# Query and key projections three pairs ahead, one query remainder earlier on VectorE, and half rows stored by the first stage

## The chip, the core and the metric

The kernel runs on one core of a Trainium2 chip. The metric is device time in microseconds, the median of the runs of the same program. Five engines matter: TensorE (PE in the profile, with PEld for its weight loads), VectorE (DVE), ScalarE (ACT), GpSimd (POOL) and SyncE (SP), which here issues nearly all DMAs.

## What is computed

For 16 sequences of 512 tokens with 256 channels, in float32:

```
xn  = layernorm(x)
h   = layernorm(xn) * ln_scale + ln_bias
q,k = rope(h @ w_down_q.T @ w_up_q.T), rope(h @ w_down_kv.T @ w_up_k.T)   # 16 heads of 64
v   = h @ w_down_kv.T @ w_up_v.T
a   = softmax(q @ k.T / 8) @ v @ w_out.T + xn
f   = mixture of 8 experts on xn: each expert takes exactly 1024 of the 8192 tokens
out = x + a + f
```

The order of the experts' tokens comes from an exact choice of the 1024 best scores for each expert in turn (the routing), which is done in small steps beside the attention.

## The kernel before

There are three stages, one after the other.

**First stage** (`layer_norm_stage`). Four groups of four sequences. VectorE takes the statistics of x, GpSimd makes scale and offset from them in ten small dependent steps (`ln_rows`), VectorE writes the twice normalised rows z into the left half of the buffer `zb` (L147), and ScalarE writes the "base" of the result, x plus its layer norm, as one scale and one offset for each token, into the right half (L204). SyncE waits for both halves of a sequence (L96 and L98) before it loads the next group's x over the same buffer, and then stores whole rows of 512 values to a scratch tensor (L103). TensorE and ScalarE make the routing scores.

**Attention stage** (`attention_stage`). The 16 sequences are taken one after the other, each in eight pairs of heads. The body of the loop treats an even and an odd sequence; the last two stand unrolled behind it. Every engine runs its own list of work, written out by hand, and waits on semaphores. g counts pairs over all sequences, p is the pair's place in its sequence.

The exact float32 product is made of two float32r parts: a rounded part (ScalarE, `rounded`) and a remainder (`k_rest` on VectorE for both heads, `q_rest` on GpSimd for the first head and on VectorE for the second). A pair's way is: `project` on TensorE (three matmuls into the one PSUM bank `xb`, called at_mixed), `rotate` on VectorE (L940, reads the bank and writes two products into `rot`), `cross` on SyncE (two DMAs that swap odd and even partitions), `sum_k` and `sum_q` on GpSimd (L1056, L1050), `rounded` on ScalarE (L727, L730), the remainders (L924, L929, L1043), `stack` on SyncE (DMAs that build the operands), the row maxima of the scores (`maxima` on TensorE, L546, in four parts j=0..3, and `reduce` on VectorE, L933, for each part), the scores (L564, L565), the exponentials (ScalarE, L737), the product with v (`times_v`, L575), the row sums (`denominators` L587, `den_rows` L948, `den_merged` L594, `reciprocals` L952, L954) and `normalise` (L961).

In the turn of pair p, TensorE issues in this order: maxima(0) of pair p+1, project k of pair p+2, scores(0), maxima(1), scores(1), project q of pair p+2, scores(2), maxima(2), den_merged of p-1, scores(3), a small count for the routing, maxima(3), three parts of times_v, the transposed maxima, the denominators, the last part of times_v. The maxima have one buffer, so maxima(j) waits for reduce(j-1). The bank `xb` is used by projections, denominators and counts in turn, and each use waits until the one before is read.

VectorE issues in the same turn: a routing step, den_rows of p-1, k_rest of p+1 (second head), reduce(0), rotate k, reduce(1), rotate q, reciprocals and normalise of p-1, reduce(2), the count, q_rest of p+1 (second head), reduce(3), k_rest of p+2 (first head), a routing step. GpSimd issues: q_rest of p+1 (first head), sum_k of p+2, sum_q of p+2, and behind them, in the turn of p=4, the remainder of the next sequence's h (L1038, at_hs) and in the turn of p=5 that of its latents (L1038, at_cl). TensorE makes the transposes of the next sequence at the end of the scores of p=4 and its latents there in p=5. `sum_k` waits for both k_rest of the pair before, `sum_q` for both q_rest of the pair before, since `kr` and `qr` are single buffers; `rotate` of a pair waits for the sum of the pair before, since `rot` is single too.

After the eighth pair TensorE makes the output projection, VectorE adds the base, which SyncE has loaded back from the scratch rows in p=5 (L463), and SyncE stores the result.

**Expert stage** (`ffn_stage`). It gathers the rows, runs the experts and scatters. Nothing in it is changed.

## Time and profile before

| what | us |
|---|---|
| median of three runs | 3257.17 (3253.25 to 3263.53) |
| the profiled execution: its own time | 3254.68 |
| the profiled execution: span from first to last instruction | 3252.8 |
| first stage, until the attention stage's first load | 140.1 |
| TensorE busy | 2807.8 (86%) |
| VectorE busy | 2105.6 (65%) |
| ScalarE busy | 1174.9 (36%) |
| GpSimd busy | 871.4 (27%) |
| mean granted TensorE clock | 0.914 of full speed |

The attention stage runs from 140 to about 2826 us. A busy engine is one that executes; a matmul at half the clock counts as busy all the same, so the granted clock has to be read beside the busy share. In a row of the timeline the number in brackets is how long the engine had been idle before the instruction, and behind it stands what ended that.

### The profile page before, as it was taken

The numbers are of one execution on the slowest core, as the hardware profiler recorded it, in microseconds if no ns is written. First come the engines' busy times: TensorE is split into PE (matmuls) and PEld (weight loads), VectorE is DVE, ScalarE is ACT, GpSimd is POOL, SyncE is SP. The second block draws the span as 40 slices with busy tenths as digits, with TensorE's granted clock in tenths as the row PEclk, the third lists the DMA queues.
The fourth block names the chain that finished last, engine by engine and source line by source line (L and its number), as shares of the span: only waits on it lengthen the run. The fifth ranks groups of instructions, "written<-read, shape, count | busy, mean of one in ns | idle before, by whom it ended". The sixth has DMA issues, their size and how long they took to land. (4 is left out here: it accounts for less than half of the span.)

```text
span 3252.8 us, 43436 instructions
## 1 busy us (share of the span) xinstructions
PE 2807.8 (86%) x12978; PEld 1713.7 (53%) x12978; DVE 2105.6 (65%) x3174; ACT 1174.9 (36%) x1575; POOL 871.4 (27%) x657
## 2 busy tenths in 40 slices
PE   3579988998889888988898889888988887599998
PEld 1244545554545455545454545454545453388887
DVE  4468675867586758675867586758675545256665
ACT  3434343434343434343434343434343322133332
POOL 2122221212121212121213121312132433234433
PEclk8779999999999999999999999999999888799999
DMA  6322221222122212222222222222223322232431
GB/s 221 141 65 69 59 69 56 68 59 67 57 69 59 66 57 69 59 66 58 68 59 66 60 66 60 65 60 66 62 62 59 55 50 49 60 117 92 126 114 39
DMA packets 161957, 234.92 MB, mean 72 GB/s; under 512 B 34096, under 2 KB 79152, under 8 KB 161712
## 3 DMA queue, kind: packets, MB, share of 16 engines
q1 hardware_dynamic: 151344, 206.80, 22.2%
q0 software_dynamic: 10368, 25.21, 2.4%
q8 instruction: 110, 1.80, 0.2%
q14 instruction: 135, 1.11, 0.1%
HBM read 63.59 MB, written 33.59 MB: 30 GB/s over the span
## 5 line engine op out<-in xcount | busy, mean ns | idle before, releaser
L737 ACT ACTIVATE at_probs<-at_ring 128x1024 f32<-128x1024 f32 x512 | 525.4, 1026 | 777.9 <-PE at_ring L565 777.8
L933 DVE TENSOR_REDUCE at_mx<-at_maxima 128x2 f32<-128x1024 f32 x512 | 624.0, 1219 | 166.0 <-PE at_maxima L546 161.7
L575 PE MATMUL at_out<-at_probs,at_V 128*64 128x512 f32 x2048 | 624.9, 742 | 0.8 <-DVE at_oT L961 0.8
L546 PE MATMUL at_maxima<-at_kA,at_qC 128*128 128x512 f32 x1024 | 374.5, 449 | 210.7 <-DVE at_mx L933 171.7
L1056 POOL TENSOR_TENSOR at_kr<-at_rot,at_crossed 128x512 f32<-128x512 f32 x128 | 164.2, 1283 | 1308.1 <-DMA at_crossed<-at_rot 1308.1
L564 PE MATMUL at_ring<-at_qC,at_kA 128*128 128x512 f32 x1024 | 437.6, 427 | 27.1 <-issue 27.1
L565 PE MATMUL at_ring<-at_qD,at_kB 65*128 65x512 f32 x1024 | 423.6, 414 | 0.0
L546 PEld LDWEIGHTS at_maxima<-at_kA,at_qC 128*128 128x128 f32 x1024 | 181.0, 200 | 365.9 <-DVE at_mx L933 204.2
L575 PEld LDWEIGHTS at_out<-at_probs,at_V 128*64 128x64 f32 x2048 | 153.3, 166 | 396.4 <-issue 388.2
L940 DVE TENSOR_TENSOR at_rot<-at_mixed,at_turns 128x1024 f32<-128x1024 f32 x256 | 313.5, 1225 | 56.8 <-PE at_mixed L487 42.7
L924 DVE TENSOR_TENSOR at_kA<-at_kr,at_kA 64x512 fp32r<-64x512 f32 x256 | 204.8, 800 | 195.3 <-ACT at_kA L730 187.8
L727 ACT CAST at_qC<-at_qr 64x512 fp32r<-64x512 f32 x256 | 157.7, 616 | 417.3 <-POOL at_qr L1050 414.2
L1050 POOL TENSOR_TENSOR at_qr<-at_rot,at_crossed 128x512 f32<-128x512 f32 x128 | 162.0, 1266 | 346.2 <-DVE at_qD L929 295.3
L587 PE MATMUL at_mixed<-at_probs,ones 128*32 128x512 f32 x2048 | 246.2, 598 | 9.2 <-DVE at_rt_work L857 9.2
L564 PEld LDWEIGHTS at_ring<-at_qC,at_kA 128*128 128x128 f32 x1024 | 207.7, 203 | 77.3 <-issue 32.2
L1043 POOL TENSOR_TENSOR at_qD<-at_qr,at_qC 64x512 fp32r<-64x512 f32 x128 | 212.1, 1657 | 107.7 <-ACT at_kA L730 107.5
L565 PEld LDWEIGHTS at_ring<-at_qD,at_kB 65*128 65x128 f32 x1024 | 207.7, 203 | 43.4
L615 PE MATMUL at_maxima<-at_wo,at_oT 128*128 128x256 f32 x1024 | 228.9, 382 | 0.0
L615 PEld LDWEIGHTS at_maxima<-at_wo,at_oT 128*128 128x128 f32 x1024 | 192.0, 190 | 37.8 <-issue 13.0
L1274 PE MATMUL ff_ps_o<-ff_w,ff_hh 128*128 128x256 f32 x1536 | 201.8, 283 | 9.3 <-DVE ff_hh L1365 9.3
L1274 PEld LDWEIGHTS ff_ps_o<-ff_w,ff_hh 128*128 128x128 f32 x1536 | 197.5, 188 | 20.5 <-DVE ff_hh L1365 12.0
L948 DVE STREAM_TRANSPOSE at_rec<-at_mixed 128x512 f32<-128x512 f32 x128 | 91.8, 717 | 136.9 <-PE at_mixed L587 124.7
(163 smaller groups left out, 3479.4 us busy)
## 6 DMA issues: line engine op xcount, KB each, us to landing
at_crossed<-at_rot SPq DMA_DIRECT2D x512, 128.0 KB, 2.0
at_qC<-at_qC SPq DMA_DIRECT2D x256, 128.0 KB, 2.2
at_kB<-at_kA SPq DMA_DIRECT2D x256, 128.0 KB, 2.4
rows_scratch<-ln_zb SPq DMA_DIRECT2D x16, 1024.0 KB, 8.5
at_zr<-rows_scratch SPq DMA_DIRECT2D x32, 512.0 KB, 3.5
ff_raw<-in_w SPq DMA_DIRECT2D x16, 1024.0 KB, 8.0
ln_x<-in_x SPq DMA_DIRECT2D x16, 512.0 KB, 3.8
rows_scratch<-at_zr SPq DMA_DIRECT2D x16, 512.0 KB, 3.3
```

Of the source, the lines that this page charges most:

```text
L546: last = T.matmul(mb[:, i], qC[:, par, head, q * P:(q + 1) * P], kA[:, par, head], start=True, stop=True)
L564: T.matmul(slot[:, head], kA[:, par, head, keys], qC[:, par, head], start=True, stop=False)
L565: last = T.matmul(slot[:, head], kB[0:DH + 1, par, head, keys], qD[0:DH + 1, par, head], start=False, stop=True)
L575: last = T.matmul(po[head * DH:(head + 1) * DH], V[:, kt, h * DH:(h + 1) * DH], probs[:, p % 2, kt, head], start=(kt == 0), stop=(kt == TQ ...
L587: last = T.matmul(xb[r:r + 32], t["ones"][:, 0:32], probs[:, p % 2, 2 * half + j, head], start=(half == 0), stop=(half == TQ // 2 - 1))
L615: last = T.matmul(mb[:, q // 2, (q % 2) * D:(q % 2 + 1) * D], oT[:, p, q * P:(q + 1) * P], wo[:, p], start=(p == 0 and q % 2 == 0), stop=( ...
L737: A.activation(probs[:, p % 2, kt], ring[ring_local(b, "S", p, kt) % 2][:], ACT.Exp, scale=SCALE).then_inc(ring_read, 1)
L924: V_.tensor_tensor(kA[o, par, head], kr[s], kA[s, par, head].bitcast(F32), ALU.subtract).then_inc(alo_ready, 1)
L933: V_.tensor_reduce(mx[:, 2 * j:2 * j + 2], mb[:], AX.X, ALU.max, negate=True).then_inc(m_read, 1)
L940: V_.tensor_tensor(rot[:, 0 if what == "q" else 1], xb[:].unsqueeze(1).broadcast_to([P, 2, S]), turns[:], ALU.mult).then_inc(x_read, 1)
L1043: G.tensor_tensor(qD[0:DH, p % 2, 0], qr[0:DH], qC[0:DH, p % 2, 0].bitcast(F32), ALU.subtract).then_inc(qlo_ready, 1)
L1274: last = T.matmul(acc(q), xx, ww, start=(f == 0 and m == 0 and q % 2 == 0), stop=(f == NF - 1 and m == 2), skip_group_check=True)
```

## The change

- First stage: `zb` holds z alone and the stores write the left half of each scratch row (half the bytes). ScalarE's base activations are gone, and with them SyncE's wait for them. VectorE copies the scales and offsets of the base of each group (128 x 32 values) into a table `base_rows` that stays until the attention stage.
- Attention stage, residual: in p=5 SyncE loads x itself instead of the base; in p=2 VectorE copies the sequence's eight columns out of the table; in p=6, behind `rounded`, ScalarE applies scale and offset in place (four activations of 128 x 256); VectorE's final add waits for these.
- Attention stage, lookahead: project, rotate and cross of pair p+3 stand where those of p+2 stood. The sums, the rounding, the remainders and the stacking of p+2 stay where they were. Pair 2 of the first sequence is projected, rotated and crossed ahead of the loop. The next sequence's transposes move from p=4 to p=3, its latents from p=5 to p=4, and the two remainders of GpSimd with them.
- VectorE's q_rest of p+1 moves from its place behind reduce(2) and the count to the place between reduce(0) and rotate k.
- The routing's scratch tile shrinks from 10 rows to 7; three of its rows move to another tile. The instructions are the same.

```diff
 layer_norm_stage
-        zb = sb("ln_zb", [P, GB, TQ, 2 * D])
+        zb = sb("ln_zb", [P, GB, TQ, D])
...
                     sp.wait_ge(sem["z_ready"], GB * i + k + 1)
                     sp.sem_inc(sem["passed"], 1)
-                    sp.wait_ge(sem["base_ready"], GB * i + k + 1)
-                    sp.sem_inc(sem["passed"], 1)
                     if not last:
                         load(i + 1, k)
...
-                    sp.dma_start(t["rows_by_seq"][GB * i + k], zb[:, k]).then_inc(sem[f"stored{k}"], 16)
+                    sp.dma_start(t["rows_by_seq"][GB * i + k][:, :, 0:D], zb[:, k]).then_inc(sem[f"stored{k}"], 16)
...
                 dve.wait_ge(sem["rows_ready"], i + 1)
+                nc.vector.tensor_copy(t["base_rows"][:, :, bass.ds(GB * TQ * i, GB * TQ)],
+                                      rows[:, 1:3].rearrange("p w g t -> p w (g t)")).then_inc(sem["base_ready"], 1)
 scalar
-                        act.wait_ge(sem[f"stored{j}"], 16 * i + 16)
-                        for q in range(TQ):
-                            last = nc.scalar.activation(zb[:, j, q, D:2 * D], x[:, j, q], ACT.Identity,
-                                                        bias=rows[:, 2, j, q:q + 1], scale=rows[:, 1, j, q:q + 1])
-                        last.then_inc(sem["base_ready"], 1)
 attention_stage
+        AHEAD = 3
+        Z_AT, C_AT = PAIRS - AHEAD - 2, PAIRS - AHEAD - 1
 sync
-                    if not last or p + 2 < PAIRS:
+                    if not last or p + AHEAD < PAIRS:
                         for what in ("k", "q"):
-                            cross(x_at(xs, (what, p + 2)), what, g + 2)
+                            cross(x_at(xs, (what, p + AHEAD)), what, g + AHEAD)
...
-                        sp.dma_start(zr[:], t["rows_by_seq"][b][:, :, D:2 * D]).then_inc(res_loaded, 16)
+                        sp.dma_start(zr[:], t["x"][b].rearrange("(t p) d -> p t d", p=P)).then_inc(res_loaded, 16)
 tensor
                         if ahead:
-                            project(x_at(xs, (what, p + 2)), what, p + 2, b + (p + 2) // PAIRS)
+                            project(x_at(xs, (what, p + AHEAD)), what, p + AHEAD, b + (p + AHEAD) // PAIRS)
...
-                    if p == 4 and not last:
+                    if p == Z_AT and not last:
                         transpose_z(b + 1, ring_at(b, "z"))
-                    if p == 5 and not last:
+                    if p == C_AT and not last:
                         latents(b + 1, ring_at(b, "c"))
...
+            for j, what in enumerate(("k", "q")):
+                project(4 + j, what, 2, 0)
             each_pair(pe, body)
 scalar
+            def residual(b):
+                act.wait_ge(base_taken, b + 1)
+                act.wait_ge(res_loaded, 16 * b + 16)
+                for q in range(TQ):
+                    last = A.activation(zr[:, q], zr[:, q], ACT.Identity, bias=base[:, 1, q:q + 1], scale=base[:, 0, q:q + 1])
+                last.then_inc(base_ready, 1)
...
+                    if p == 6:
+                        residual(b)
 vector
                         if ahead:
-                            rotate(x_at(xs, (what, p + 2)), what, g + 2)
+                            rotate(x_at(xs, (what, p + AHEAD)), what, g + AHEAD)
...
+                    if p == 2:
+                        dve.wait_ge(base_ready, b + BASE0)
+                        V_.tensor_copy(base[:], t["base_rows"][:, :, bass.ds(TQ * b, TQ)]).then_inc(base_taken, 1)
                     route_first(i, xs, last_two, PAIRS * odd + p)
                     if p:
                         den_rows(xs, g - 1, p - 1)
                     if nxt:
                         k_rest(g + 1, p + 1, 1)
                     red(0)
+                    if nxt:
+                        q_rest(g + 1, p + 1)
                     turn("k")
                     red(1)
                     turn("q")
...
                     if ("total", p) in X[xs[1]]:
                         take_total(xs, p)
-                    if nxt:
-                        q_rest(g + 1, p + 1)
                     red(3)
-                    if ahead:
+                    if after:
                         k_rest(g + 2, p + 2, 0)
...
-                dve.wait_ge(res_loaded, 16 * b + 16)
+                dve.wait_ge(base_ready, b + 1 + BASE0)
 gpsimd
-                    if p == 4 and not last:
+                    if p == Z_AT and not last:
                         rest(hs[:, 1], h32[:], hs[:, 0], hhi_ready, b + 2, hlo_ready)
-                    if p == 5 and not last:
+                    if p == C_AT and not last:
                         rest(cl[:, 1], h32[:], cl[:, 0], chi_ready, b + 2, clo_ready)
```

## Rows read from the trace of the kernel before

**Rows 1.** Waits over the whole span: engine, line, releaser, total us, times, longest.

```profile
ACT at_qC L727 <- POOL at_qr L1050: 414.2, 128, 12.3
...
PE at_maxima L546 <- DVE at_mx L933: 171.7, 115, 1.9
...
PE at_mixed L485 <- DVE at_rec L948: 22.9, 15, 2.2
```

**Rows 2.** Timeline of one ordinary pair: start us, duration us, engine, line, operands, idle before.

```profile
1038.95 1.23 DVE L933 TENSOR_REDUCE at_mx<-at_maxima 128x2 f32<-128x1024 f32 x1 [0.22 <-PE at_maxima L546]
1040.21 1.23 DVE L940 TENSOR_TENSOR at_rot<-at_mixed,at_turns 128x1024 f32<-128x1024 f32 x1
...
1042.68 1.23 DVE L940 TENSOR_TENSOR at_rot<-at_mixed,at_turns 128x1024 f32<-128x1024 f32 x1
...
1047.35 0.69 DVE L929 TENSOR_TENSOR at_qD<-at_qr,at_qC 64x512 fp32r<-64x512 f32 x1
```

**Rows 3.** The same pair on TensorE, and maxima(3) of the turn with the transposes.

```profile
1041.79 0.39 PE L485 MATMUL at_mixed<-at_cl,at_wq 128*128 128x512 f32 x1
...
1043.96 0.40 PE L594 MATMUL at_mixed<-at_rec,merge 128*128 128x16 f32 x2
...
1047.30 0.73 PE L546 MATMUL at_maxima<-at_kA,at_qC 128*128 128x512 f32 x2 [1.80 <-DVE at_mx L933]
...
1246.33 0.73 PE L546 MATMUL at_maxima<-at_kA,at_qC 128*128 128x512 f32 x2 [0.92 <-DVE at_mx L933]
```

**Rows 4.** The same stretch on GpSimd, and ScalarE's first exponential of the turn after.

```profile
1048.21 1.27 POOL L1050 TENSOR_TENSOR at_qr<-at_rot,at_crossed 128x512 f32<-128x512 f32 x1 [2.55 <-DVE at_qD L929]
...
1057.85 1.03 ACT L737 ACTIVATE at_probs<-at_ring 128x1024 f32<-128x1024 f32 x1 [3.67 <-PE at_ring L565]
```

**Rows 5.** Two turns by window: from:to us, busy us of each engine, granted clock, DMA.

```profile
1220.00:1237.20 17.20, 15.40 (x69) 7.86 (x67) 14.14 (x22) 6.63 (x9) 4.31 (x3) 0.90 0.22 62
1237.20:1252.80 15.60, 14.68 (x78) 8.32 (x76) 12.80 (x20) 7.88 (x11) 2.54 (x2) 1.00 0.25 68
```

**Rows 6.** Timeline of the turn behind the transposes (p=5), and the start of p=6.

```profile
1254.22 2.40 POOL L1038 TENSOR_TENSOR at_hs<-at_h,at_hs 128x1024 fp32r<-128x1024 f32 x1 [5.72 <-ACT at_hs L702]
...
1255.46 1.22 DVE L940 TENSOR_TENSOR at_rot<-at_mixed,at_turns 128x1024 f32<-128x1024 f32 x1
...
1256.57 1.28 POOL L1043 TENSOR_TENSOR at_qD<-at_qr,at_qC 64x512 fp32r<-64x512 f32 x1
...
1259.16 0.40 PE L594 MATMUL at_mixed<-at_rec,merge 128*128 128x16 f32 x2
...
1263.37 0.71 PE L546 MATMUL at_maxima<-at_kA,at_qC 128*128 128x512 f32 x2
...
1270.80 2.34 POOL L1038 TENSOR_TENSOR at_cl<-at_h,at_cl 128x1024 fp32r<-128x1024 f32 x1 [4.94 <-ACT at_cl L711]
...
1270.97 2.72 DVE L924 TENSOR_TENSOR at_kA<-at_kr,at_kA 64x512 fp32r<-64x512 f32 x1
```

**Rows 7.** Timeline of the first stage and its end.

```profile
28.15 5.26 DVE L147 TENSOR_SCALAR ln_zb<-ln_x,ln_mv,ln_rows 128x256 f32<-128x256 f32 x16 [9.96 <-POOL ln_rows L194]
...
37.97 2.07 ACT L204 ACTIVATE ln_zb<-ln_x,ln_rows 128x256 f32<-128x256 f32 x4
...
44.13 1.41 DVE L119 BATCH_NORM_STATS2 ln_stats<-ln_x 128x6 f32<-128x256 f32 x4 [2.06 <-DMA ln_x<-in_x]
...
56.99 5.26 DVE L147 TENSOR_SCALAR ln_zb<-ln_x,ln_mv,ln_rows 128x256 f32<-128x256 f32 x16 [0.44 <-POOL ln_rows L194]
...
133.84 0.19 DVE L161 COPY scores<-ln_ps_t 128x32 f32<-128x32 f32 x1 [0.47 <-PE ln_ps_t L247]
140.10 0.39 SPq L407 DMA_DIRECT2D at_zr<-rows_scratch  x1
```

**Rows 8.** SyncE's own waits between 20 and 141 us.

```profile
...
SPq L98 <- ACT ln_zb L204: 29.6, 15, 3.2
SPq L111 <- DMA rows_scratch<-ln_zb: 9.1, 2, 6.4
```

More of the change, by code:

```diff
@@ L293, in attention_stage @@
         mx = sb("mx", [P, MROWS])
+        base = sb("base", [P, 2, TQ])
         mrows = sb("mrows", [MROWS, P], R)
@@ L362, in x_order @@
             for p in range(PAIRS):
-                ahead = p + 2 < PAIRS or kind != "odd_last"
-                order += [("k", p + 2), ("q", p + 2)] if ahead else []
+                ahead = p + AHEAD < PAIRS or kind != "odd_last"
+                order += [("k", p + AHEAD), ("q", p + AHEAD)] if ahead else []
                 order += [("sum", p - 1)] if p else []
@@ L378, in attention_stage @@
         X = {kind: {u: n for n, u in enumerate(x_order(kind))} for kind in KINDS}
+        X_FIRST = 2 * AHEAD
         X_EVEN, X_ODD, X_EVEN_LAST = [len(X[kind]) for kind in KINDS[:3]]
         def x_uses(i, odd, last):
-            before = 4 + (X_EVEN + X_ODD) * i + ((X_EVEN_LAST if last else X_EVEN) if odd else 0)
+            before = X_FIRST + (X_EVEN + X_ODD) * i + ((X_EVEN_LAST if last else X_EVEN) if odd else 0)
             return before, ("odd" if odd else "even") + ("_last" if last else "")
@@ L475, in _ @@
                         stack(0, 0, head)
+            for j, what in enumerate(("k", "q")):
+                cross(4 + j, what, 2)
             each_pair(sp, body)
@@ L607, in earlier @@
                 pe.wait_ge(rt_list, 2 * e + (1 if xs[1] == "even_last" else j + 1))
[L608 to L609 removed]
+                T.matmul(xb[:, 0:NT], t["before"][:], w[:, 5 + j], start=True, stop=True)
+                T.matmul(xb[:, NT:2 * NT], t["ones"][:], w[:, 5 + j], start=True, stop=True).then_inc(x_full, 1)
             def out_pair(b, p):
@@ L625, in body @@
                     g = PAIRS * b + p
-                    ahead = not last or p + 2 < PAIRS
+                    ahead = not last or p + AHEAD < PAIRS
                     nxt = not last or p + 1 < PAIRS
@@ L680, in _ @@
             maxima_rows(0)
+            for j, what in enumerate(("k", "q")):
+                project(4 + j, what, 2, 0)
             each_pair(pe, body)
@@ L867, in route_choose @@
                 prefix(xs, 0)
-                link(V_.tensor_scalar(w[:, 5], w[:, 5], one[:, 6:7], None, ALU.is_lt))
-                link(V_.tensor_tensor(w[:, 5], w[:, 5], w[:, 8], ALU.mult))
-                link(V_.tensor_tensor(w[:, 9], w[:, 5], w[:, 4], ALU.add))
+                link(V_.tensor_scalar(w[:, 2], w[:, 2], one[:, 6:7], None, ALU.is_lt))
+                link(V_.tensor_tensor(w[:, 2], w[:, 2], w[:, 5], ALU.mult))
+                link(V_.tensor_tensor(w[:, 6], w[:, 2], w[:, 1], ALU.add))
                 dve.sem_inc(rt_list, 1)
@@ L967, in body @@
                     g = PAIRS * b + p
-                    ahead = not last or p + 2 < PAIRS
+                    ahead = not last or p + AHEAD < PAIRS
+                    after = not last or p + 2 < PAIRS
                     nxt = not last or p + 1 < PAIRS
@@ L1029, in _ @@
             k_rest(1, 1, 0)
+            for j, what in enumerate(("k", "q")):
+                rotate(4 + j, what, 2)
             each_pair(dve, body)
@@ L1077, in body @@
                         sum_q(g + 2)
-                    if p == 4 and not last:
+                    if p == Z_AT and not last:
                         rest(hs[:, 1], h32[:], hs[:, 0], hhi_ready, b + 2, hlo_ready)
-                    if p == 5 and not last:
+                    if p == C_AT and not last:
                         rest(cl[:, 1], h32[:], cl[:, 0], chi_ready, b + 2, clo_ready)
```

74 lines of the change are left out of this document (35 added, 39 removed).

## The prediction

> **What bounds the kernel now.** I read the windows first, then the waits, then the timeline of one turn of a pair (there are 128), since a share of busy time says little here. Two windows [rows 5] show the same work in 17.20 and in 15.60 us. In the first TensorE is idle for 1.8 us (17.20 - 15.40) and its granted clock is 0.90, in the second it is idle for 0.92 us at the same place and the clock stays at 1.00 [rows 3, 5]. So TensorE is nearly full, and an idle stretch costs twice: by itself, and by the stretch at 1.2 in place of 2.4 GHz that follows (17.20 - 15.60 is 1.6 us, of which some 0.9 is idleness and the rest, with the transposes of about 1 us that the second window has on top, is the slow clock: about 1.7 us).
>
> The waits name what TensorE stands still for [rows 1]: the row maxima (L546) wait for VectorE's reduction (L933), 171.7 us in 115 waits. The next name is the projection (L485) waiting for the transpose of the sums (L948), 22.9 us in 15 waits, one for most sequences. ScalarE's 414.2 us of waiting for GpSimd's q sum are the largest of the three, but ScalarE has 3.67 us to spare before the first exponential of a turn [rows 4], so they bound nothing.
>
> The timeline of one turn shows the loop that decides [rows 2, 3]. After maxima(0) VectorE works without a gap worth naming: reduce(0) at 1038.95, rotate k 1040.21, reduce(1), rotate q 1042.68, reciprocals and normalise, reduce(2). TensorE's maxima(3) start at 1047.30, when reduce(2) is done, after 1.80 us of idleness. The way back from maxima(3) to the next maxima(0) is TensorE's own. So in a turn the period is VectorE's chain from reduce(0) to reduce(2) plus TensorE's tail. q_rest stands at 1047.35 [rows 2], behind reduce(2): at present outside that chain.
>
> **The change, part by part.** The working is against the profiled execution, 3254.68 us of its own time (span 3252.8); the median of the runs, 3257.17, is 2.5 us above it.
>
> 1. *q_rest into the chain.* It takes 0.69 us, 0.72 with the hand-over, and now stands between reduce(0) and rotate k. Of this the chain gives back little: rotate q used to start some 0.1 us late, behind projection q. Rotate k ends at 1042.16 in place of 1041.44, TensorE's projection q, which stood at 1041.79 [rows 3], waits 0.4 us for the bank, rotate q starts at 1043.33 in place of 1042.68, den_merged at 1044.61 in place of 1043.96, maxima(3) at 1047.95 in place of 1047.30. That is +0.65 us. What stands between den_merged and maxima(3) is the same on both engines, so the idleness before maxima(3) stays 1.80 us and the slow clock behind it stays too; the new waits (0.4 and 0.2 us) come on top. Is the rotation ready? It now waits for the sum of pair p+2 in the same turn. sum_k may start when k_rest is done at 1038.74 (0.22 us before reduce(0)), plus a hand-over of 0.17 as between q_rest and sum_q (1048.04 to 1048.21) [rows 2, 4], and with 1.27 us ends at 1040.2; rotate k would start at 1040.93. sum_q runs 1041.1 to 1042.3 and rotate q starts at 1043.3. Both ready, with 0.7 and 1.0 us to spare. This holds for p=2, 3, 6 and 7 of 15 sequences and p=2 to 4 of the last, 63 turns: 63 x 0.65 = **+41 us**. From below, if the chain hid half of it, 0.3; from above 0.9, if the added waits lengthen a slow stretch: 19 to 57.
>
> The Trainium skill bears on this placement: its page "SBUF — State Buffer", section "Who interferes with whom", says that VectorE and GpSimd share a pair of SBUF ports, and that a VectorE operation with two SBUF inputs and a GpSimd operation that reads SBUF shut each other out for a whole instruction. The trace agrees: a k_rest issued 0.17 us behind GpSimd's at_cl took 2.72 us [rows 6], while q_rest, of the same shape, takes 0.69 [rows 2]. By the rule q_rest would be held if sum_k ended after 1040.21; by the working above it ends just before. Each 0.1 us that it ends later would add 0.1 us to each of the 63 turns, 6 us in all.
>
> 2. *The turn behind the transposes.* This is where the lookahead costs most. GpSimd works in order: the remainder of the next sequence's h (at_hs), q_rest, then the sums. Up to now rotate k of this turn waited for a sum of the turn before. Now it waits for sum_k of its own turn, behind all of them. With the times of p=5 [rows 6], now those of p=4: at_hs 1254.22 to 1256.6, q_rest 1.28 to 1257.85, sum_k 1.27 to 1259.15, rotate k at 1259.25, where it stood at 1255.46: 3.8 us late. VectorE's own q_rest collides with at_hs and then with GpSimd's q_rest, up to 0.5 us more. From there rotate k 1.23, reduce(1), rotate q 1.23 put den_merged at 1262.9 in place of 1259.16 [rows 6]. Behind it TensorE has 4.21 us of its own up to maxima(3) (1259.16 to 1263.37), scores and latents, so all of the 3.7 us is passed on. TensorE stands idle for over 3 us in one piece before projection q, in a turn that had no slow clock; the price of a slow stretch, from part 1, is up to 1.7 us, of which I take 1.0, since part of it lies beside VectorE's chain. Together 3.7 + 0.3 + 1.0 = 5.0 us in 15 sequences: **+75 us**. Bounds: 3.0 (at_hs earlier, no slow stretch) to 6.5 (two slow stretches): 45 to 98.
>
> 3. *The turn behind the latents (p=5 now).* GpSimd's at_cl and q_rest hold up rotate k in the same way, but there TensorE waits for at_cl itself to begin its projection and k_rest is held until 1273.7 [rows 6] already. I take 0.2 us a sequence: **+3 us** (0 to 15).
>
> 4. *Pairs 0 and 1.* In p=0 the chain has no reciprocals but gets q_rest too: +0.5. ScalarE's rounding no longer waits for sum_q, which no longer waits for q_rest, so k_rest of p+2 comes right behind reduce(3), and VectorE is 1 to 2 us earlier at den_rows of p=1. The wait of 22.9 us in 15 cases [rows 1], 1.5 us each, goes, and reduce(0) of that turn comes 1.75 us earlier. With the +0.65 of p=1: 0.5 + 0.65 - 1.75 = -0.6 us in 16 sequences: **-10 us** (-40, if the doubled slow stretch of p=1 also shortens, to +10). What is late next there is q_rest in the chain.
>
> 5. *First stage.* SyncE's wait for the base goes, 29.6 us in 15 waits [rows 8]. The last x of a group was asked for after the last base (37.97 + 2.07 = 40.04) and its statistics started at 44.13 [rows 7]. Now it is asked for when z is done, at 28.15 + 5.26 = 33.4, 0.2 later for the added copy, and lands by 37.7. VectorE's four statistics of 1.41 us start at 33.6 and the last then runs from 37.8, 6.3 us earlier. What follows (GpSimd's steps and the scores) is as long as before, so the period between z at 28.15 and 56.99 [rows 7] goes from 28.8 to 22.5: 3 x 6.3 = 19 us. At the end the last stores are half as large and start some 5 us earlier. SyncE waited 9.1 us for stores [rows 8] and the attention began at 140.10, 6.1 us after the last score copy (133.84 + 0.19) [rows 7]; now the scores end the stage and 5 us go. **-24 us** (-12 if the half rows land slower, to -30). ScalarE's table load moves in front of its first activation of the norm, which has that slack.
>
> 6. *The rest.* Pair 2 ahead of the loop: two projections and rotations, 2.7 us more before the first turn, and two fewer at the end, where p=5 of the last sequence loses both rotations from its chain: **+1 us** (-2 to +4). ScalarE's four residual activations cost 4 x 0.52 (2.07 for four) [rows 7] = 2.1 us in p=6, inside the 3.67 us before the first exponential [rows 4]; without that cover they would cost 2.1 x 16 = 33 us. The load of x has the size of the load that it replaces. The copies of eight columns and the moved routing tiles: nothing.
>
> Sum: 41 + 75 + 3 - 10 - 24 + 1 = **+86 us**. 3254.7 + 86 = 3341 on the profiled execution's basis, 3257.2 + 86 = **3343 us** on that of the median.
>
> **The rivals.** *(A) GpSimd keeps up:* at_hs and the sums interleave so that rotate k is not held behind the transposes. Then part 2 is an ordinary turn, 15 x 0.65 = 10 in place of 75: +21, 3278 us. For it: all that GpSimd does in such a turn (2.40, 1.28 and two sums of 1.27) fills 6.2 of 17 us; against it: its order is fixed and at_hs waits for ScalarE until 1254.22 [rows 6]. *(B) The chain hides q_rest, and the earlier rounding pays everywhere:* faster. Part 1 becomes 0, part 2 as in A but 0, part 4 its better end, -40, part 5 -24: 3257 - 64 = 3193 at most, about 3215 with half of part 4. For it: ScalarE's 414.2 us of waiting do shrink [rows 1]. Against it: they are on no chain that ends a turn. It decides where the wait before maxima(3) is not VectorE's chain; from 0.2 us a turn on, the 24 us of the first stage are lost again beside part 2. *(C) The clock's luck turns:* the longer period moves the idle stretches so that the slow stretch falls away in a part of the turns. An idle stretch of 0.92 us left the clock up, one of 1.80 did not [rows 3, 5]. If a third of some 80 slow stretches of 1.7 us went, -45: 3298. *(D) The clock gets worse:* doubled slow stretches in the turns of part 2 and a third of the others: +45, 3388.
>
> **How the numbers follow.** Forecast 0.53, A 0.14, B 0.11, C 0.12, D 0.10. The time is the forecast's, 3343 us. Its own range, from the bounds of parts 1 to 5, is 3310 to 3370. The range over the cases, leaving out B and the far end of D, is 3272 to 3385. A difference under 0.3%, 10 us, can't be told from none. A, C, D and the forecast are all slower by more; between them and B lies little: faster 0.11, same 0.04, slower 0.85.
>
> **What would show it.** Part 1: in an ordinary turn rotate k starts 1.98 us behind reduce(0) in place of 1.26, TensorE shows a wait of about 0.4 us at projection q, the wait before maxima(3) is still 1.8 us, and the window is 17.8 to 17.9 us long. Part 2: behind the transposes VectorE's rotation waits for GpSimd's sum of k for 2.5 us or more, TensorE's projection q for over 3 us, and the turn is about 22 us long. Part 4: the projection's wait for L948 is gone. Part 5: the attention's first load stands at about 116 us, and the distance between two z is 22.5 us. If rotate k in the turn behind the transposes starts within 2.5 us of reduce(0), part 2 is wrong and with it most of the sum.

## The result: 4.25% slower, outside the range

Before took 3259.59 us beside the changed kernel, and the changed kernel 3397.14 us (median; 3391.97 to 3403.45). The ratio is 1.0425, with a 95% interval of 1.0399 to 1.0451: 138 us slower, where +86 (3343 us) was forecast and 3385 was the end of the range. The direction was right, the size was not.

The page of the kernel after: its span, the mean granted clock by slices of the span (tenths), and one group of instructions (busy us, mean ns of one, idle before and its releaser):

```profile
span 3393.5 us, 43493 instructions
PEclk8698989898989898989898989888989888889999
L949 DVE TENSOR_TENSOR at_rot<-at_mixed,at_turns 128x1024 f32<-128x1024 f32 x256 | 313.6, 1225 | 133.5 <-POOL at_kr L1071 82.8
```

The rotation, 1225 ns, costs what it cost before; what is new is that about every second slice has a granted clock of 0.8 only (before, nearly every slice of the attention has 0.9), and that the rotation waits for GpSimd. The mean granted clock fell from 0.914 to 0.894. Each stretch of these traces has one of two clocks, 2.4 or 1.2 GHz; at 1.2 GHz stand 561 us of the trace before and 724 us of that after. The waits of the kernel after (engine, line, releaser: us, times, longest) say where, beside [rows 1]:

```profile
PE at_maxima L544 <- DVE at_mx L942: 172.6, 115, 1.9
PE at_mixed L483 <- DVE at_rot L949: 101.0, 49, 9.0
DVE at_rot L949 <- POOL at_kr L1071: 82.8, 30, 8.5
```

The wait before the maxima is what it was (171.7). The last two are new: GpSimd's sum of k holds VectorE's rotation in 30 turns, two for most sequences, and through it TensorE's projection q. Gone are the projection's 22.9 us of waiting for L948 and SyncE's 29.6 us for the base [rows 8].

Windows of four turns in a row of one sequence, from one transposed maxima to the next (window: its us, busy us of PE, PEld, DVE, ACT, POOL, granted clock, DMA share, GB/s). Before, p=3 to 6:

```profile
1052.39:1069.66 17.27, 15.47 (x69) 7.87 (x68) 14.13 (x22) 6.63 (x9) 4.31 (x4) 0.90 0.22 61
1069.66:1085.58 15.92, 14.99 (x78) 8.18 (x77) 12.90 (x23) 6.64 (x9) 2.65 (x3) 1.00 0.21 62
1085.58:1102.97 17.39, 16.65 (x84) 9.90 (x83) 14.16 (x22) 9.13 (x12) 6.39 (x4) 1.00 0.31 91
1102.97:1124.73 21.76, 17.59 (x72) 9.02 (x70) 15.89 (x24) 8.68 (x11) 8.31 (x5) 0.84 0.20 55
```

After, p=2 to 5, the turns with the same work:

```profile
1070.85:1088.54 17.69, 15.75 (x69) 7.80 (x68) 13.46 (x21) 6.62 (x9) 3.84 (x3) 0.90 0.21 60
1088.54:1104.50 15.96, 14.92 (x77) 8.23 (x75) 12.03 (x19) 6.62 (x9) 2.58 (x2) 1.00 0.24 68
1104.50:1129.67 25.17, 20.94 (x81) 12.94 (x79) 15.33 (x23) 9.00 (x12) 6.50 (x4) 0.80 0.15 43
1129.67:1152.75 23.08, 17.70 (x71) 8.10 (x69) 13.89 (x20) 8.57 (x11) 8.13 (x5) 0.85 0.23 69
```

An ordinary turn is 0.42 us longer, the turn with the transposes as long as before, the turn behind them 7.8 us longer at a clock of 0.80 in place of 1.00, the turn behind the latents 1.3 us longer. A clock of 0.80 over 25.17 us is 2 x 0.20 x 25.17 = 10 us at 1.2 GHz.

All turns summed by kind, from the starts of the 128 transposed maxima of each trace, give the whole difference (kinds, not numbers of p, are compared, as the transposes moved by one pair):

| kind of turn | before | after | difference | forecast |
|---|---|---|---|---|
| ordinary (p=2, 3, 7 before; 2, 6, 7 after) | 837.4 | 877.0 | +39.6 | +31 |
| with the transposes | 263.0 | 261.0 | -2.0 | +10 |
| behind the transposes | 277.4 | 388.7 | +111.3 | +75 |
| behind the latents | 355.3 | 374.0 | +18.7 | +3 |
| p=0 and p=1 | 869.4 | 866.0 | -3.4 | -10 |
| span up to the first of them | 187.8 | 171.1 | -16.8 | -24 |
| span behind the last of them | 462.5 | 455.6 | -6.9 | 0 |

The +41 of part 1 stand in the first two lines (48 and 15 of its 63 turns); the +1 of part 6 has no line of its own. The differences add up to that of the spans, 3393.5 - 3252.8 = 140.7. The lines take in the last two sequences, which stand unrolled and whose turns are irregular in both kernels. In the fourteen sequences of the loop the turns behind the transposes take 241.0 us before and 343.6 after.

The turn behind the transposes in the kernel after (start, duration, engine, line, operands, idle before):

```profile
1108.42 1.21 DVE L942 TENSOR_REDUCE at_mx<-at_maxima 128x2 f32<-128x1024 f32 x1
1109.01 2.39 POOL L1053 TENSOR_TENSOR at_hs<-at_h,at_hs 128x1024 fp32r<-128x1024 f32 x1 [13.36 <-ACT at_hs L702]
1109.56 2.38 DVE L938 TENSOR_TENSOR at_qD<-at_qr,at_qC 64x512 fp32r<-64x512 f32 x1
1111.35 1.71 POOL L1058 TENSOR_TENSOR at_qD<-at_qr,at_qC 64x512 fp32r<-64x512 f32 x1
1113.03 1.25 POOL L1071 TENSOR_TENSOR at_kr<-at_rot,at_crossed 128x512 f32<-128x512 f32 x1
1114.31 1.23 DVE L949 TENSOR_TENSOR at_rot<-at_mixed,at_turns 128x1024 f32<-128x1024 f32 x1 [2.37 <-POOL at_kr L1071]
1115.59 0.79 PE L483 MATMUL at_mixed<-at_cl,at_wq 128*128 128x512 f32 x1 [4.23 <-DVE at_rot L949]
```

GpSimd's three steps stand in a row, and rotate k starts 5.89 us behind reduce(0), where it started 1.26 us behind it in an ordinary turn of before [rows 2]: 4.6 us late. On the way VectorE's remainder of q, 0.68 us elsewhere, takes 2.38, and GpSimd's takes 1.71. TensorE stands still for 4.23 us, and projection q then takes 0.79 us, where it takes 0.50 in an ordinary turn (below).

An ordinary turn of after, for the 0.65 of part 1:

```profile
1074.70 1.22 DVE L942 TENSOR_REDUCE at_mx<-at_maxima 128x2 f32<-128x1024 f32 x1 [0.22 <-PE at_maxima L544]
1075.84 0.68 DVE L938 TENSOR_TENSOR at_qD<-at_qr,at_qC 64x512 fp32r<-64x512 f32 x1
1076.55 1.23 DVE L949 TENSOR_TENSOR at_rot<-at_mixed,at_turns 128x1024 f32<-128x1024 f32 x1
1077.83 0.50 PE L483 MATMUL at_mixed<-at_cl,at_wq 128*128 128x512 f32 x1
1080.11 0.40 PE L592 MATMUL at_mixed<-at_rec,merge 128*128 128x16 f32 x2
1083.45 0.73 PE L544 MATMUL at_maxima<-at_kA,at_qC 128*128 128x512 f32 x2 [1.80 <-DVE at_mx L942]
```

Rotate k starts 1.85 us behind reduce(0) (1.98 forecast, 1.26 before), den_merged 5.41 us behind it (5.01 before [rows 2, 3]). The idleness before maxima(3) is 1.80 us, as forecast.

### The profile page after: what moved, and what is told of

Read it like the earlier page. It is cut to its first block and busy times, and to the rows that moved or that the text cites. A ratio compares the mean times of both kernels' runs of the same rounds, so it can differ in the third digit from the quotient of the medians.

```text
span 3393.5 us, 43493 instructions
## 1 busy us (share of the span) xinstructions
PE 2896.6 (85%) x12978; PEld 1744.1 (51%) x12978; DVE 2087.9 (62%) x3194; ACT 1172.1 (35%) x1575; POOL 832.7 (25%) x657
## 5 line engine op out<-in xcount | busy, mean ns | idle before, releaser
L573 PE MATMUL at_out<-at_probs,at_V 128*64 128x512 f32 x2048 | 644.0, 763 | 0.8 <-DVE at_oT L970 0.8
L544 PE MATMUL at_maxima<-at_kA,at_qC 128*128 128x512 f32 x1024 | 384.4, 459 | 215.4 <-DVE at_mx L942 172.6
L563 PE MATMUL at_ring<-at_qD,at_kB 65*128 65x512 f32 x1024 | 430.5, 420 | 0.0
L949 DVE TENSOR_TENSOR at_rot<-at_mixed,at_turns 128x1024 f32<-128x1024 f32 x256 | 313.6, 1225 | 133.5 <-POOL at_kr L1071 82.8
L1058 POOL TENSOR_TENSOR at_qD<-at_qr,at_qC 64x512 fp32r<-64x512 f32 x128 | 175.1, 1368 | 523.2 <-ACT at_kA L730 523.1
L718 ACT CAST at_mrows<-at_maxima 8x128 fp32r<-8x128 f32 x128 | 32.5, 254 | 620.6 <-PE at_maxima L549 620.6
L613 PEld LDWEIGHTS at_maxima<-at_wo,at_oT 128*128 128x128 f32 x1024 | 192.2, 190 | 37.6 <-issue 13.0
L933 DVE TENSOR_TENSOR at_kA<-at_kr,at_kA 64x512 fp32r<-64x512 f32 x256 | 193.2, 755 | 17.9 <-ACT at_kA L730 6.3
```

The lines of the kernel that those rows point to most:

```text
L544: last = T.matmul(mb[:, i], qC[:, par, head, q * P:(q + 1) * P], kA[:, par, head], start=True, stop=True)
L563: last = T.matmul(slot[:, head], kB[0:DH + 1, par, head, keys], qD[0:DH + 1, par, head], start=False, stop=True)
L573: last = T.matmul(po[head * DH:(head + 1) * DH], V[:, kt, h * DH:(h + 1) * DH], probs[:, p % 2, kt, head], start=(kt == 0), stop=(kt == TQ ...
L613: last = T.matmul(mb[:, q // 2, (q % 2) * D:(q % 2 + 1) * D], oT[:, p, q * P:(q + 1) * P], wo[:, p], start=(p == 0 and q % 2 == 0), stop=( ...
L933: V_.tensor_tensor(kA[o, par, head], kr[s], kA[s, par, head].bitcast(F32), ALU.subtract).then_inc(alo_ready, 1)
L949: V_.tensor_tensor(rot[:, 0 if what == "q" else 1], xb[:].unsqueeze(1).broadcast_to([P, 2, S]), turns[:], ALU.mult).then_inc(x_read, 1)
```

## The experiments

Ten more kernels were timed, each beside the kernel before. The theory was that the order of GpSimd's steps behind the transposes makes the loss, half as lateness, half as slow clock; the rival, that the remainder of q in VectorE's chain and a clock that fell everywhere made it.

**The lookahead of two, remainder of q in its old and in its new place.**

```diff
-        AHEAD = 3
+        AHEAD = 2          # both kernels; cross, project and rotate of pair 2 ahead of the loop go too
 # ah2_qold alone:
...
                     red(0)
-                    if nxt:
-                        q_rest(g + 1, p + 1)
...
+                    if nxt:
+                        q_rest(g + 1, p + 1)
                     red(3)
```

> The changed kernel with the lookahead back at two pairs and q_rest back behind reduce(2): the first stage with half rows and the residual from x are all that is left of the change. If the first stage gives what the two traces show (first load of the attention at 122.6 in place of 140.1 us) and the residual's activations are hidden, the time is 17 us below before, 3242 us. Rival: the residual's load, copy or activations cost something in the attention stage; then it is at or above 3259.

> As ah2_qold, but q_rest stands between reduce(0) and rotate k as in the change; lookahead two pairs. My theory (q_rest lengthens VectorE's chain by 0.4 to 0.65 us in each of some 110 turns, nothing else): 45 to 70 us above ah2_qold, 3287 to 3312 us. Rival 1 (the moved q_rest is nearly free, the lookahead costs all): within 15 us of ah2_qold. Rival 2 (the move explains nearly all of the 138 us through slow clock): 3360 or more.

Measured: 3223.1 us with q in its old place (ratio 0.9896, 0.9870 to 0.9922) and 3290.1 in its new place (1.0107, 1.0083 to 1.0131). So the first stage's edit with the residual's is worth -34, twice the 17 us expected of it; the moved remainder costs +67 at a lookahead of two, inside the 45 to 70 expected; and the lookahead of three, as made, +107 (104 by the ratios). In the traces 84 us of the latter stand in the turns behind the transposes and 21 in those behind the latents. The first transposed maxima stand at 171.6 us in the first of the two (187.8 before): 16 us of its gain lie in the first stage. The other 19 lie in the attention, mostly in p=1 and p=6 of the odd sequences, and the mean granted clock rose from 0.914 to 0.923. Which of the edits (the fewer tiles of routing, the other load, the base) shifts them was not tried.

The 67 us are hardly the clock's: its mean is 0.923 in both. A window of q old, p=3:

```profile
1028.54:1045.58 17.04, 15.24 (x69) 7.96 (x67) 14.14 (x22) 6.62 (x9) 4.33 (x4) 0.90 0.23 63
```

and of q new, p=3 of the same sequence:

```profile
1050.22:1067.90 17.68, 15.76 (x69) 7.80 (x67) 13.55 (x20) 6.62 (x9) 3.81 (x3) 0.90 0.21 60
```

The ordinary turn is 0.64 us longer at the same clock. The turns behind the transposes take 305.1 us in all against 279.2: 26 us of the 67 stand there, where VectorE's remainder of q meets GpSimd's at_hs and mostly takes 1.5 to 2.5 us in place of 0.68. So the 67 us are not the price of the chain alone. And p=2 is at 0.82 in most sequences, where it is at 0.90 in q old, for which slow stretches are gone elsewhere.

**GpSimd's remainder of h behind the sums**, everything else as in the kernel after.

```diff
-                    if p == Z_AT and not last:
+                    if p == Z_AT + 1 and not last:
                         rest(hs[:, 1], h32[:], hs[:, 0], hhi_ready, b + 2, hlo_ready)
```

At its new place in the list the step comes behind both sums of the turn in which it runs.

> The changed kernel, with GpSimd's remainder of the next sequence's h moved from the end of the turn with the transposes to behind both sums of the turn after. The theory that rotate k of that turn is held behind at_hs and GpSimd's q_rest, and that the slow clock follows from it: the wait of 2.4 us for the sum of k goes, the turn shrinks from 25.2 to about 17.7 us, 15 sequences x 6 to 7.5 us = 90 to 110 us below the changed kernel, 3287 to 3307 us. Rival (TensorE's own longer work, or something else in the lookahead, makes the turn long): less than 30 us below it.

Measured: 3241.4 us (0.9950, 0.9929 to 0.9971), 156 less than after, where 90 to 110 was expected, and just below before. The turn behind the transposes and the one behind the latents:

```profile
1054.27:1071.35 17.08, 16.72 (x81) 9.54 (x80) 13.72 (x23) 9.01 (x12) 4.94 (x3) 1.00 0.23 63
1071.35:1092.99 21.64, 16.23 (x72) 7.89 (x71) 13.89 (x20) 8.57 (x11) 8.14 (x5) 0.92 0.24 73
```

25.17 us became 17.08, at a full clock. The sums by kind give -106.9 us there, -18.7 behind the latents, and -37 in p=1, 2 and 6, which the change of this step doesn't touch: there the slow stretches became fewer. Why they did is not shown. Its timeline shows rotate k 2.03 us behind reduce(0):

```profile
1058.18 1.22 DVE L942 TENSOR_REDUCE at_mx<-at_maxima 128x2 f32<-128x1024 f32 x1
1058.34 1.29 POOL L1071 TENSOR_TENSOR at_kr<-at_rot,at_crossed 128x512 f32<-128x512 f32 x1 [5.81 <-DVE at_kA L933]
1060.21 1.22 DVE L949 TENSOR_TENSOR at_rot<-at_mixed,at_turns 128x1024 f32<-128x1024 f32 x1
1061.59 2.41 POOL L1053 TENSOR_TENSOR at_hs<-at_h,at_hs 128x1024 fp32r<-128x1024 f32 x1
```

**TensorE kept busy through the wait**, everything else as in after. The work of maxima(1) is issued again eight times in the turn behind the transposes, between the scores and projection q; it computes nothing new.

```diff
-                    mxs(1)
-                    scores(b, g, p, 1)
+                    if p == C_AT and not last:
+                        again = maxima(g + 1, p + 1, 1, b, "again")
+                        scores(b, g, p, 1)
+                        again()          # both matmuls of maxima(1), eight times
+                    else:
+                        mxs(1)
+                        scores(b, g, p, 1)
```

> The changed kernel, with the two matmuls of maxima(1) repeated eight times (3.7 us at full clock, same result) in the turn behind the transposes, between scores(1) and projection q, where TensorE stood idle for 4.23 us. Nothing of the chain of VectorE and GpSimd changes. If half of the 8 us that this turn has grown by is the slow clock after the idle stretch: the clock stays up, the turn falls from 25.2 to about 21.5 us, 15 x 3.5 = 50 us below the changed kernel, 3345 us. Rival (the turn is long by waiting alone, or the repeated matmuls come to lie in the way): no gain or a loss, 3390 to 3410.

Measured: 3325.9 us (1.0209, 1.0184 to 1.0234), 71 less than after, where 50 was expected, with 240 matmuls more. The turn:

```profile
1085.21:1106.22 21.01, 20.35 (x97) 12.54 (x95) 15.26 (x23) 9.01 (x12) 6.58 (x4) 1.00 0.18 51
```

The lateness stays, the clock is 1.00, the turn 4.2 us shorter. Against the 17.1 us of the turn with h's remainder behind the sums, the lateness costs 21.0 - 17.1 = 3.9 us and the clock 25.2 - 21.0 = 4.2, where 1.0 was put down for it. Over the fourteen sequences of the loop these turns take 237.2 us with h's remainder behind the sums, 294.3 filled and 343.6 in after: 4.1 us a sequence are lateness and 3.5 are clock. The clock's part is less than 4.2 because three of the fourteen take 22.3 us at a clock of 0.92, though TensorE stands still for 4.25 us in them as in the others.

**GpSimd's sum of k ahead of its remainder of q**, in every turn, on top of the moved remainder of h.

```diff
+                    if ahead:
+                        sum_k(g + 2)
                     if nxt:
                         q_rest(g + 1, p + 1)
                     if ahead:
-                        sum_k(g + 2)
                         sum_q(g + 2)
```

> The kernel after with h's remainder behind the sums, as in hs_later (3241 us), and GpSimd's sum of k ahead of its q remainder in every turn. Theory (in the turn behind the latents rotate k waits for the latents' remainder, the q remainder and the sum in a row): the q remainder's 1.3 to 1.7 us leave that chain in 15 turns, -10 to -25 us, and the ordinary turn does not change since its rotation was ready by 0.4 us. Sum: 3215 to 3235. Rival (sum_q becomes the late one: 1.28 us later, with only some 1 us to spare in the ordinary turn): +0.2 to 0.4 us in 63 turns, 3255 to 3270.

Measured: 3331.7 us (1.0222, 1.0199 to 1.0245): 90 slower, not 6 to 26 faster, and more than the rival had. Neither had seen what the timeline of an ordinary turn shows:

```profile
1076.08 1.28 POOL L1071 TENSOR_TENSOR at_kr<-at_rot,at_crossed 128x512 f32<-128x512 f32 x1 [12.60 <-DVE at_kA L933]
1077.32 1.29 POOL L1058 TENSOR_TENSOR at_qD<-at_qr,at_qC 64x512 fp32r<-64x512 f32 x1
1077.36 1.80 DVE L938 TENSOR_TENSOR at_qD<-at_qr,at_qC 64x512 fp32r<-64x512 f32 x1
1079.19 1.22 DVE L949 TENSOR_TENSOR at_rot<-at_mixed,at_turns 128x1024 f32<-128x1024 f32 x1
```

GpSimd's remainder starts 0.04 us ahead of VectorE's, which then takes 1.80 us in place of 0.68, until GpSimd's is done. Of VectorE's 128 remainders 64 take about 1.8 us here, and 1 in the run without this edit: 1.1 us more in the chain of half of the turns, some 70 of the 90 us. Nor was there the gain that had been expected behind the latents: rotate k comes 1.24 us earlier there and the turns take 355.6 us in place of 355.3. This is the rule that part 1 weighed (the Trainium skill, "SBUF — State Buffer", "Who interferes with whom": a VectorE operation with two SBUF inputs and a GpSimd operation that reads SBUF shut each other out). The trace agrees: 1.80 against 0.68 us, 2.38 us beside at_hs, and on GpSimd's side 1.71 us beside VectorE's remainder against 1.26 alone.

**The first part of the product with v ahead of maxima(3)**, to put work into the idleness of 1.80 us; the same edit on five kernels (tv0 is on ah2_qold).

```diff
+                    times_v(b, g, p, 0)
                     mxs(3)
-                    for kt in range(TQ - 1):
+                    for kt in range(1, TQ - 1):
                         times_v(b, g, p, kt)
```

> The lookahead of two with the remainder of q in its old place (3223 us) and one edit on TensorE: the first part of the product with v goes ahead of maxima(3), into the 1.8 us of idleness that stands there in most turns. Theory (idleness and the slow stretch behind it are TensorE's loss): 1.8 us become work in some 100 turns and the slow stretch of 3.4 us (1.7 us of time) behind it goes in most: 17.3 to about 15 us a turn, between -120 and -230 us: 2990 to 3100 us, granted clock above 0.95. Rival 1 (VectorE's chain sets the turn and takes the same time round whatever TensorE does): maxima(3) come at the same place, the turn stays at 17.2, and the time within 15 us of 3223. Rival 2 (the maxima are only pushed later by the exponential that the product waits for): slower, by up to 40 us.

> The kernel before with the same single edit on TensorE (first part of the product with v ahead of maxima(3)). If the edit works it works here as well: 3257 less the same 120 to 230 us. If tv0 gains and this does not, the gain of the first stage's edit and of this one hang together through the places where the clock falls.

> hs_later (3241 us) and the edit of tv0 on TensorE. With the idleness before maxima(3) filled, the lookahead of three has its own chain on VectorE (0.45 to 0.65 us longer in a turn, as q's remainder stands in it). Theory: it gains as tv0 does, but stays 20 to 50 us above tv0 where VectorE's chain then sets the turn: 3020 to 3140 us. Rival (TensorE alone then sets the turn, and q's remainder is hidden): within 10 us of tv0 or below it.

> The kernel after, h's remainder ahead of the sums as the change has it, with the one edit on TensorE that keeps the clock up in most turns (first part of the product with v ahead of maxima(3)). It differs from hs_later_tv0 (3086 us) only in where h's remainder stands. Theory (half of what the turn behind the transposes lost was the rotation that comes 4.6 us late, half the clock): with the clock up elsewhere the late rotation still costs its 4.6 us in 15 turns and the idle stretch ahead of projection q still lets the clock fall once there: 15 x (4.6 + 1.7) = 95, 3180 us (3150 to 3200). Rival (the 156 us between after and hs_later are a chain of 10 us a sequence, whatever the clock does): 3240 us.

> Lookahead of two, the remainder of q between reduce(0) and rotate k, and the same edit on TensorE. It differs from tv0 (3174 us) only in where q's remainder stands. Theory (in the chain that instruction costs 0.45 us a turn, and the rest of the 67 us that it cost without the edit were slow stretches at new places): 100 turns x 0.3 to 0.5 = 30 to 50 us: 3205 to 3225. Rival (67 us are all chain): 3241. Rival (with the idleness filled TensorE sets the turn and q's remainder lies in its shadow): within 10 us of 3174.

| on | without, us | with, us | ratio to before (95%) | granted clock with |
|---|---|---|---|---|
| before | 3256.4 | 3184.6 | 0.9779 (0.9762 to 0.9795) | 0.953 |
| lookahead 2, q old | 3223.1 | 3174.2 | 0.9737 (0.9707 to 0.9768) | 0.951 |
| lookahead 2, q new | 3290.1 | 3179.8 | 0.9731 (0.9713 to 0.9749) | 0.951 |
| after, h behind the sums | 3241.4 | 3086.4 | 0.9478 (0.9462 to 0.9494) | 0.960 |
| after | 3397.1 | 3181.8 | 0.9739 (0.9723 to 0.9755) | 0.940 |

Each ratio is to the kernel before of the same comparison, and differences between comparisons are best read from the ratios. The edit gains everywhere. On the kernels with a lookahead of two, before included, it gains only 50 to 120 us: on before and on lookahead 2 with q old it had been given 120 to 230. With h behind the sums it was expected to end 20 to 50 us above lookahead 2 with q old; it ended 88 us below, so there the rival held. The window of tv0, and those of the lookahead of three with both edits (ordinary, with the transposes, behind them, behind the latents):

```profile
993.21:1010.09 16.88, 14.57 (x70) 7.26 (x68) 14.11 (x22) 6.53 (x10) 4.33 (x3) 1.00 0.22 62
```

```profile
966.39:982.03 15.64, 14.57 (x69) 7.16 (x67) 13.61 (x23) 6.63 (x9) 3.83 (x3) 1.00 0.24 68
982.03:997.53 15.50, 15.13 (x78) 8.08 (x76) 13.56 (x22) 6.63 (x9) 3.83 (x3) 1.00 0.25 70
997.53:1015.70 18.17, 17.43 (x81) 9.43 (x80) 14.10 (x27) 9.01 (x12) 4.92 (x3) 1.00 0.23 62
1015.70:1034.87 19.17, 14.84 (x72) 7.34 (x70) 14.04 (x22) 8.57 (x11) 8.14 (x5) 1.00 0.28 81
```

TensorE does the same work in both, 14.57 us of it, at a full clock. In tv0 the turn is still 16.88 us: 2.3 us of TensorE's idleness are left, and the next wait in line is the projection's for the read of the bank:

```profile
PE at_mixed L481 <- DVE at_rec L954: 101.5, 70, 2.4
```

With the lookahead of three the corresponding wait is 11.1 us in 14 cases, and the turn takes 15.64 us. So this is where the lookahead gives something, and it could not be seen while the maxima set the turn: 88 us between 3174.2 and 3086.4. In the traces 44 us of it stand in the ordinary turns and 28 in those with the transposes. These two kernels also differ in the places of q's remainder and of h's; the 12 us behind the transposes may be h's. The version with both edits is the fastest kernel here, 5.2% below the kernel before.

The pairs say more. After against its version with h behind the sums, both with the edit: 3181.8 - 3086.4 = 95 us, where 95 was expected (85 by the ratios); the turns behind the transposes differ by 86.8. In the loop they take 22.8 to 25.7 us in after's version, and one of the shortest shows a clock of 0.93:

```profile
1024.21:1046.99 22.78, 18.78 (x81) 10.68 (x79) 15.07 (x27) 9.00 (x12) 6.72 (x4) 0.93 0.18 50
```

Lookahead of two, q new against q old, both with the edit: 3179.8 against 3174.2, with intervals of the ratios that overlap. The remainder of q in VectorE's chain costs nothing that shows in the total, where without the edit it cost 67 us; 3205 to 3225 was expected, and the rival that it lies in TensorE's shadow held. It still costs 11 us behind the transposes, where it meets at_hs (318.9 us against 307.8), and ordinary turns are 12 us shorter in all.

## Why the prediction was wrong

The step that failed is the term for the clock in part 2: 1.0 us a sequence was put down for the slow stretch behind TensorE's long wait, and the runs show 3.5. The same slow clock, which part 3 left out, makes about half of that part's miss.

*Part 1, the remainder of q in the chain (+41).* +37.6 in the same turns, but put together otherwise. The mechanism is seen (remainder, rotate k, projection, rotate q and den_merged, each later). An ordinary turn is 0.42 us longer, not 0.65: rotate k comes 0.13 us earlier than worked out and den_merged 0.40 later than before, not 0.65. With the transposes the turn is 0.4 us longer in every second sequence of the loop (15.58 and 15.98 us) and no longer in the others (15.92 and 15.96). And p=6, which follows the turn behind the latents, is 20.45 us long at a clock of 0.83 in every second sequence, which nothing in the forecast had: some 19 us. That the total came out right is luck; the misses cancel.

*Part 2, behind the transposes (+75).* +111. The queue in front of rotate k is there as forecast, and its lateness had the right size in the end: 3.7 + 0.3 = 4.0 us a sequence were put down, and in the loop the filled turns are (294.3 - 241.0) / 14 = 3.8 us longer than before. Its parts were off. Rotate k was put at 3.8 us late, it is 4.6 late, as this turn's reduce(0) comes 0.6 us before at_hs begins, and GpSimd's own remainder takes 1.71 us, not 1.28, with VectorE's beside it. Not all of this reaches the end of the turn. Of the signs named for this part, projection q waits over 3 us (4.23), the rotation waits 2.37 us where 2.5 or more was said, and the turn is 25.2 us long, not 22. The collision of VectorE's remainder, put at up to 0.5, takes 1.7 us (2.38 - 0.68), hidden beside GpSimd's steps, which end later.

What failed is the clock: 1.0 us was taken of a slow stretch priced at 1.7, because one such stretch had followed an idleness of 1.80 us. An idleness of 4.23 us brought 10 us at 1.2 GHz, and the run that fills it shows 4.2 us for it in such a turn and 3.5 on average. The bounds of the part, 3.0 to 6.5 us a sequence, had two slow stretches as their far end and did not hold the loop's (343.6 - 241.0) / 14 = 7.3.

One turn of the 111 us has another cause, which the forecast did not have either. In the first of the two unrolled sequences this turn grows by 11 us (16.33 to 27.45). GpSimd's list there also has four scatters of the routing, 5 us, between at_hs and the remainder of q, and the rotation waits 7.3 us. With h's remainder moved it still takes 26.94 us.

*Part 3, behind the latents (+3).* +18.7. The queue is the same as in part 2:

```profile
1133.73 2.69 POOL L1053 TENSOR_TENSOR at_cl<-at_h,at_cl 128x1024 fp32r<-128x1024 f32 x1 [18.23 <-ACT at_cl L711]
1136.39 1.73 POOL L1058 TENSOR_TENSOR at_qD<-at_qr,at_qC 64x512 fp32r<-64x512 f32 x1
1138.08 1.28 POOL L1071 TENSOR_TENSOR at_kr<-at_rot,at_crossed 128x512 f32<-128x512 f32 x1
1139.40 1.23 DVE L949 TENSOR_TENSOR at_rot<-at_mixed,at_turns 128x1024 f32<-128x1024 f32 x1 [2.43 <-POOL at_kr L1071]
```

It was said that TensorE waits for at_cl anyway and so hides it. It does wait for at_cl, but behind that the remainder and the sum, 3.0 us, stand one after the other in front of the rotation. The queue alone doesn't explain the 18.7 us, though. The run with h behind the sums has the same queue here, with rotate k as late, and its turns take 355.3 us, exactly those of before. One even sequence of before, of after and of that run, counted from 0 (rotate k 1.24, 5.51 and 5.53 us behind reduce(0)):

```profile
942.55:964.30 21.75, 17.23 (x69) 8.94 (x68) 17.25 (x26) 8.99 (x12) 8.22 (x5) 0.84 0.19 54
959.07:982.11 23.04, 18.54 (x69) 9.80 (x68) 16.28 (x24) 8.57 (x11) 7.76 (x5) 0.78 0.23 70
913.38:935.14 21.76, 17.25 (x69) 8.94 (x67) 16.19 (x24) 8.57 (x11) 7.78 (x5) 0.84 0.25 74
```

So in the even sequences the wait is hidden, as the forecast said, and the 1.3 us are the clock. In the odd ones the turn is 1.3 us longer at the clock of before (23.08 at 0.85, 21.75 at 0.84); there the lateness does reach the end, and in the other run a clock of 0.92 makes up for it.

*Part 4 (-10).* -3.4. The wait for L948 is gone as said, and p=1 is 12.7 us shorter in all. p=0 is 9.3 longer, 4.8 of it in the first sequence, where the projections and rotations of the pair ahead of the loop are paid (18.10 and 22.89 us).

*Part 5, first stage (-24).* -17.5 up to the first load of the attention (122.56 us, not 116), -16.8 up to the first maxima. The end of the stage gave 6.0 us, about the 5 forecast; the three periods gave 12.1, not 19. The distance of two z is 54.10 - 28.73 = 25.4 us, not 22.5. VectorE in the first stage of after:

```profile
38.72 2.89 DVE L117 BATCH_NORM_STATS2 ln_stats<-ln_x 128x6 f32<-128x256 f32 x8 [0.45 <-DMA ln_x<-in_x]
53.35 0.19 DVE L161 COPY scores<-ln_ps_t 128x32 f32 x1 [0.57 <-PE ln_ps_t L238]
53.98 0.18 DVE L142 COPY base_rows<-ln_rows 128x32 f32 x1 [0.44 <-issue]
```

The statistics wait for the loads, and the last four instructions run from 40.2 us (38.72 + 1.45), not 37.8. The four loads of 512 KB are now asked for within 4.2 us (8.9 before), and land 5.5 us after their issue (median; 3.8 before). The other part is that z and the new copy in front of it come behind VectorE's copies of the scores: the copy starts 1.3 us after its rows are ready at 52.7; before, z started 0.4 us after them. That the loads slow each other is read from the trace; no run tested it.

*Part 6 (+1).* The 4.8 us of the first turn against 2.7, and 6.9 us less behind the last maxima; which of the edits gives these was not looked into. *The rivals.* D, the worse clock, is nearest (+131), and it is right in kind: the slow stretches behind the transposes came, longer than it had them, and with them some in 10 of 56 turns of p=2, 3, 6 and 7 in the loop (it had a third). A and B did not come, and C's luck turned the other way: the mean clock is 0.894 in place of 0.914.

*The range.* It was said to follow from the bounds of parts 1 to 5. Added up, these give about 3250 to 3430 us, which holds the measured time; 3310 to 3370 supposed that the parts miss independently. Parts 2 and 3 missed together, by the same clock.

## What to carry to other kernels

A step that is made to wait for a later step of an engine that works in order must be followed through that engine's whole list in the turns that are not ordinary: here one line in GpSimd's list was worth 156 us. A stall ahead of a nearly full TensorE is to be priced by what it does to the clock as well; filling it, be it with matmuls that compute nothing new, shows how much of the loss that is. A queue seen in the trace is not yet a cost: behind the latents the run with h moved has the same queue and loses nothing in all. And what sets the turn hides what a change gives: the lookahead of three paid some 88 us once the idleness before the maxima was filled, and an instruction that had cost 67 us became nearly free.

## What the hardware showed

The clock made half of the loss in the turn behind the transposes: 25.17 us with 10 us at 1.2 GHz, against 21.01 us with none for the same lateness and sixteen matmuls more. An idleness of 1.80 us was followed by a slow stretch before and after alike (0.90), one of 0.92 us was not (1.00) [rows 3, 5]. That holds for most of them, not for all: of the waits of 1.8 to 1.9 us ahead of maxima, 77 of 80 had a slow stretch at their end or just behind it in before, 78 of 82 in after and 70 of 80 in the run with h behind the sums; of the 15 of 0.9 to 1.0 us in each of the three, none had. And the same 4.25 us of idleness cost 10 us of slow clock in most sequences and 3.4 in three. The Trainium skill, "TensorE: Matmul & The Clock Gate", section "HAM oscillation — how this bites in real kernels", tells of a thin matmul kernel whose waits between bursts of work let the clock fall, and advises to restructure its loop so that TensorE stays at full clock. The runs agree in kind: moving a quarter of the product with v into an idle stretch raised the mean clock from 0.914 to 0.953 on the kernel before and gave 50 to 220 us on the five.

Slow stretches also come and go in turns that an edit doesn't touch: p=1, 2 and 6 gave 37 us when only GpSimd's remainder of h had moved, and the attention 19 us with the edits of the first stage and the residual. And the order of two engines decides over a whole instruction. GpSimd's remainder was begun 8 us ahead of VectorE's in the run with h behind the sums (1051.27 and 1059.32); begun 0.04 us ahead, it held VectorE's for 1.1 us in 64 turns, and the kernel was 90 us slower.
